# Constant products on TensorE in three stages of a small language model, and an input turn moved ahead of weight turns

### What is the reference?

```python
x = layernorm(token_and_window_features(ids) @ fus_w)      # (256, 256)
x = x + attention0(x)        # 16 heads of 16, causal, weights plus LoRA products
x = x + fp4_ffn(x_normed)    # below
x = x + attention1(norm(x))  # 16 heads of 64, full
for l in range(6):           # the tower
    x = x + local_attention(norm(x), l)
    x = x + gated_ffn(norm(x), l)

def fp4_quant_dequant(x):    # in blocks of 16 along the last dimension
    scale = max(abs(xb), -1) / 6
    q = GRID[searchsorted(MID, abs(xb / scale))] * sign(xb) * scale
def fp4_ffn(x):
    lin = lambda x, w: fp4_quant_dequant(x) @ fp4_quant_dequant(w).T
    return lin(silu(lin(x, w_gate)) * lin(x, w_up), w_down)     # 256 -> 704 -> 256
```

### What does the change do?

It adds constant products of 128 columns in the plain norm (12 of them, in a PSUM bank of their own) and in the first attention (11, into the bank of the values before these are written). In the feed-forward the two products of 256 columns ahead of the gate become seven of 128 columns between the weight turns. There the first half of the quantised input is turned after weight group 8 and copied out by ScalarE ahead of groups 9 to 11; ScalarE takes the magnitude of the second half of the input before group 11; and `gate` and `up` are issued by column half, so that the up's first column half comes ahead of the second input half's turn.

```diff
-def plain_norm(ph, norm):
+def plain_norm(ph, norm, warm_ps):
+        def fill(count):
+            keep_warm(pe, warm_ps[:, 0:P], norm.c["full"], norm.c["full"][:, :], count)
+
+        fill(4)
         norm.mean(pe, 0)
         norm.mean(pe, 1)
+        fill(3)
         norm.variance(pe, 0)
         norm.variance(pe, 1)
+        fill(2)
         norm.spread(pe, 0)
+        fill(2)
         norm.spread(pe, 1)
+        fill(1)
@@ first_attention
+        def fill(count):
+            keep_warm(pe, val_ps[:, 0:P], ident, mask[:, 0, 0:P], count)
-        turn_probs(0); turn_probs(1); lora_product(1); turn_probs(2); turn_probs(3); scores(1, 1); turn_probs(4); values(0, 0)
+        fill(5); turn_probs(0); fill(1); turn_probs(1); lora_product(1); turn_probs(2); turn_probs(3); fill(5); scores(1, 1); turn_probs(4); values(0, 0)
@@ quantised_feed_forward, TensorE (gate and up now take the column half c)
-            keep_warm(pe, bank, ident, raw[:, 0:S], count)
+            keep_warm(pe, bank, ident, raw[:, 0:bank.shape[-1]], count)
-        turn_weights(4, n_gate)
-        turn_weights(n_gate, n_up)
-        fill(gu_ps[:, 3, 0:S], 1)
+        for f in range(4, n_gate + 3):
+            turn_weights(f, f + 1)
+            fill(gu_ps[:, 3, 0:P], 1)
+        fill(gu_ps[:, 3, 0:P], 1)
         turn_xq(0)
-        fill(gu_ps[:, 3, 0:S], 1)
-        gate(0)
+        turn_weights(n_gate + 3, n_gate + 5)
+        fill(gu_ps[:, 3, 0:P], 1)
+        gate(0, 0)
+        turn_weights(n_gate + 5, n_up)
+        gate(0, 1)
+        up(0, 0)
         turn_xq(1)
-        up(0)
-        gate(1)
+        up(0, 1)
+        gate(1, 0)
+        gate(1, 1)
         turn_weights(n_up, n_up + 3)
-        up(1)
+        up(1, 0)
+        up(1, 1)
@@ quantised_feed_forward, ScalarE
-        keep_weights(n_gate, n_up)
+        keep_weights(n_gate, n_gate + 3)
         keep_xq(0)
+        keep_weights(n_gate + 3, n_gate + 5)
         measure_x(1)
+        keep_weights(n_gate + 5, n_up)
         silu_of(0, 0)
         silu_of(0, 1)
```

More of the change, by code:

```diff
@@ L1815, in turn_xq, with gate, up @@
             mm.then_inc(xq_turned, 1)
-        def gate(n):
+        def gate(n, c):
             pe.wait_ge(xq_kept, n + 1)
             pe.wait_ge(w_kept, n_gate)
[L1820 to L1826, removed]
-            pe.wait_ge(w_kept, n_up)
[L1828 to L1832, removed]
+            wait(pe, silu_ready, 2 * n + c - 1)
+            for k in range(KD):
+                mm = pe.matmul(gu_ps[:, c, 0:HF], xq_t[:, n, k, :], gate_t[:, k, c * HF:(c + 1) * HF], start=(k == 0), stop=(k == KD - 1))
+            mm.then_inc(gate_ready, 1)
+        def up(n, c):
+            pe.wait_ge(w_kept, n_up)
+            wait(pe, multiplied, 2 * n + c - 1)
+            for k in range(KD):
+                mm = pe.matmul(gu_ps[:, 2 + c, 0:HF], xq_t[:, n, k, :], up_t[:, k, c * HF:(c + 1) * HF], start=(k == 0), stop=(k == KD - 1))
+            mm.then_inc(up_ready, 1)
         def turn_h(n, i):
@@ L2158, in program @@
     norm4 = HalfNorm(norms, h, xr, lambda t: [(attn1.added, KD * (t + 1))], [stat_ps[:, 2, :], stat_ps[:, 0, :]], [stat_ps[:, 3, :], stat_ps[:, 1, :]])
-    plain_norm(last, norm4)
+    plain_norm(last, norm4, last.psum("warm_ps", [P, BANK]))
     def rotary_tables(pool):
```

### Where does the old version spend its time?

One profiled execution on the slowest core, in us unless ns is written; L12 is line 12 of the kernel. 1 busy time (PEld: TensorE's weight loads), 2 busy tenths in 40 slices (PEclk: granted clock), 3 DMA queues, 4 the chain that ended last, 5 costly groups with the idle time before them and its releaser, 6 DMA issues.

```text
span 533.9 us, 12025 instructions; the slowest of 8 cores (528.4 to 533.9 us)
## 1 busy us (share of the span) xinstructions
PE 516.5 (97%) x4372; PEld 396.2 (74%) x4372; DVE 367.7 (69%) x1249; ACT 318.2 (60%) x969; POOL 175.4 (33%) x211
## 2 busy tenths in 40 slices
PE   9988799999989999999999999999999999999996
PEld 7867668667754699657996589856996579865896
DVE  5798776557539963698538983589636994489833
ACT  2199444346725885377843796358852797348952
POOL 2434210100017710473106721258114741167200
PEclk9999999989999999998999999999999999999999
DMA  8960000900004065040832329050460509232000
GB/s 260 341 221 2 0 1 1 314 2 2 1 4 176 21 179 167 19 152 20 242 106 81 109 50 280 19 168 21 139 208 10 161 21 268 69 117 73 21 1 21
DMA packets 15640, 54.34 MB, mean 102 GB/s; under 512 B 9681, under 2 KB 10706, under 8 KB 13022
## 3 DMA queue, kind: packets, MB, share of 16 engines
q1 hardware_dynamic: 15259, 52.97, 32.7%
q10 hardware_dynamic: 323, 0.61, 0.4%
HBM read 50.17 MB, written 0.26 MB: 94 GB/s over the span
## 4 chain that ended last, share of the span: by engine, by line
PE 86%; DVE 6%; DMA 4%; issue 1%; POOL 1%; ACT 1%; SPq 0%; DVEq 0%; POOLq 0%; ACTq 0%
PE lay_proj_ps L938 6%; PE lay_proj_ps L926 6%; PE lay_turn_ps L1053 5%; PE lay_val_ps L999 5%; PE lay_score_ps L965 5%; PE lay_pt_ps L979 4%; PE lay_turn_ps L949 4%; PE lay_acc_ps L1012 4%; PE lay_proj_ps L1012 4%; PE lay_acc_ps L926 4%; PE lay_score_ps L926 4%; DMA tower_raw<-in_w_quant 3%; PE lay_proj_ps L1053 3%; PE lay_acc_ps L1061 3%; PE lay_proj_ps L1061 3%; PE middle_h_ps L645 2%
## 5 line engine op out<-in xcount | busy, mean ns | idle before, releaser
L1316 POOL TENSOR_TENSOR lay_rnorm<-lay_rnorm,expo 128x8 f32<-128x8 f32 x48 | 86.0, 1791 | 4.0
L1119 ACT ACTIVATE lay_probs<-lay_probs,lay_neg_max 128x128 f32<-128x128 f32 x192 | 74.3, 394 | 1.7 <-DVE lay_neg_max L1191 1.7
L1191 DVE CUSTOM_DVE_ANT_0 lay_probs<-lay_score_ps,local_mask,lay_rnorm 128x128 f32<-128x128 f32 x192 | 54.8, 348 | 5.7 <-PE lay_score_ps L965 5.7
L1320 POOL TENSOR_TENSOR lay_qk<-lay_qk,lay_rnorm 128x256 f32<-128x256 f32 x48 | 32.0, 667 | 55.6 <-DVE lay_qk L1237 54.5
L1215 DVE TENSOR_REDUCE lay_ssq<-lay_sq 128x8 f32<-128x512 f32 x48 | 32.7, 682 | 17.2 <-ACT lay_sq L1102 17.2
L1330 POOL TENSOR_TENSOR lay_rstd<-lay_var,expo 128x1 f32<-128x1 f32 x12 | 6.6, 550 | 104.3 <-DVE lay_var L1252 104.3
L1119 ACT ACTIVATION_READ_ACCUMULATOR lay_probs<-lay_probs,lay_neg_max 128x1 f32 x192 | 37.2, 194 | 0.0
L1199 DVE TENSOR_TENSOR lay_probs<-lay_probs,lay_inv_sum 128x512 f32<-128x512 f32 x48 | 34.2, 713 | 1.7
L949 PEld LDWEIGHTS lay_turn_ps<-start_consts,lay_qk 128*128 128x128 f32 x192 | 22.7, 141 | 17.0 <-issue 13.8
L938 PE MATMUL lay_proj_ps<-att,xr 128*128 128x512 f32 x72 | 34.6, 604 | 0.0
L926 PE MATMUL lay_proj_ps<-att,xr 128*128 128x512 f32 x72 | 34.6, 603 | 0.0
(11 more groups left out here) (321 smaller groups left out, 1288.6 us busy)
## 6 DMA issues: line engine op xcount, KB each, us to landing
att<-in_w SPq DMA_DIRECT2D x5, 3072.0 KB, 14.2
w_ff<-in_w_ff SPq DMA_DIRECT2D x6, 2176.0 KB, 8.8
att<-in_w SPq DMA_DIRECT2D x5, 1024.0 KB, 7.2
tower_l<-in_l_w SPq DMA_DIRECT2D x1, 4096.0 KB, 26.5
att<-in_w SPq DMA_DIRECT2D x1, 4096.0 KB, 15.7
lay_v_shift<-lay_v_sb SPq DMA_DIRECT2D x24, 128.0 KB, 2.4
tower_raw<-in_w_quant SPq DMA_DIRECT2D x1, 2240.0 KB, 16.1
tower_spare<-in_l_w SPq DMA_DIRECT2D x1, 1792.0 KB, 8.7
```

Source lines behind the costliest of these rows:

```text
L1119: act.activation(probs[:, b % SLOTS, u, j, :], probs[:, b % SLOTS, u, j, :], ACT.Exp, bias=neg_max[:, b % SLOTS, u, j:j + 1], scale=-1.0, ...
L1191: dve.tensor_tensor_reduce(probs[:, b % SLOTS, u, j, :], score_ps[:, j, u * P:(u + 1) * P], mask[:, t, :], rnorm[:, g, t, head:head + 1], ...
L1316: pool.tensor_tensor(rnorm[:, g, t, :], rnorm[:, g, t, :], expo[:, :], ALU.pow).then_inc(rnorm_ready.sem, 1)
```

### How fast was the old version?

| | before |
|---|---|
| time, median of 2 runs | 538.79 us (536.3 and 541.27) |
| profiled execution, its own time | 535.73 us |
| span, slowest core (core 0) | 533.9 us |
| spans of cores 0 to 7 | 533.9, 533.7, 528.4, 530.5, 530.2, 531.6, 530.0, 528.5 us |
| granted clock of cores 0 to 7 | 0.986, 0.988, 1.0, 0.997, 0.994, 0.994, 0.994, 1.0 |
| busy in core 0: PE, DVE, ACT, POOL | 97%, 69%, 60%, 33% |

### What was expected?

TensorE-bound stretches alternate with VectorE and ScalarE chains in which TensorE waits. Gain 2 less 0.6, about 1.5 us, plus perhaps 1 for the clock: 538.8 less 2.5 is 536.3; predicted 536.2 us, range 531.0 to 540.5.

### Did it help?

New time over old: 0.9935, so faster.

The kernel took 533.0 us (median of 40 runs) against 536.9 us before (39 runs, taken beside them): ratio 0.9935, interval 0.9913 to 0.9957. The profiled execution took 530.23 us, its slowest core (core 5) spanned 528.4 us.

A forecast was written before the change was run, and what follows sets the result against it.

The forecast's parts named there:

- The reordering: Feed-forward: gate and up run while VectorE still rounds; about 2 us back in core 0, 1 to 1.5 in core 2.
- The price of the constant products: Products pushing past TensorE's waits: 0.2 us lost in the first attention, 0.4 us around the norm behind the second attention.
- The clock: Whole kernel: perhaps 1 us more gained if the slowest core keeps its clock longer; no low clock to win back at the norm.

### Why was the prediction right in its sum and wrong in its shares?

The kernel gained 0.65% (0.9935, interval 0.9913 to 0.9957), 3.5 us on 536.9; 2.6 us were forecast (538.8 to 536.2), with the reordering as the larger part. The main cause is that the constant products keep TensorE at its full clock of 2.4 GHz through three stages in which it works with gaps; the reordering is the smaller part. On the same chip and against the same runs of the kernel before, the products put in alone took 3.1 ± 0.4 us off the span of the slowest of four cores and cut the clock lost per core from 3.8 to 0.3 us; the reordering alone took 0.9 ± 0.5 us off and left it at 3.7. That the sum came near is in part luck: the forecast put the reordering and the price of the products too high and the clock too low, and these errors cancel.

**The low clock and what it costs.** Before, the clock fell in or behind gapped stretches. In core 4 of the kernel before (windows of 2 us; the columns are length, busy of PE, PE's weight loads, DVE, ACT and POOL, granted clock, DMA):

```profile
64.00:66.00 2.00, 1.31 (x10) 1.01 (x11) 1.93 (x5) 1.29 (x4) 0.00 (x0) 1.00 0.00 0
66.00:68.00 2.00, 1.42 (x6) 0.98 (x5) 1.86 (x7) 0.99 (x3) 0.00 (x0) 0.68 0.00 0
68.00:70.00 2.00, 2.00 (x6) 1.28 (x6) 0.81 (x2) 1.11 (x3) 1.14 (x1) 0.50 0.00 0
70.00:72.00 2.00, 2.00 (x8) 1.30 (x7) 1.90 (x5) 1.32 (x2) 0.00 (x0) 0.97 0.00 0
```

TensorE had been busy 1.31 of 2 us, then, within 66 to 68 us, the clock went to half (1.2 GHz); it stayed there through the last weight turn and into the dense gate products, which begin at 69.48 us. The last three windows lose 0.64, 1.00 and 0.06 us of clock, 1.7 in all, which is 3.4 us at half clock; the feed-forward of the five cores with this drop took 1.2 to 1.4 us longer than in the three without. The Trainium skill, "TensorE: Matmul & The Clock Gate", section "HAM oscillation — how this bites in real kernels", tells of a like pattern, waits between bursts of products after which the next burst starts at the low clock, and reckons the penalty as the time at the low clock times a half. By that rule these 3.4 us would cost 1.7 us, an estimate; the trace has 1.2 to 1.4. That other engines set the pace in part of the stretch would explain the difference, but no run shows it.

**The reordering: forecast about 2 us in core 0, 1 to 1.5 in core 2, as VectorE's idle time before its long work would vanish and its own chain would set the start.** Core 0 got 2.3 us (feed-forward 41.43 to 39.15 us), of which some 1.4 was the clock; a core at full clock got 0.8 (39.99 to 39.22 in core 2). The forecast was too high for core 2 because VectorE idled less there than in core 0, where it waited 2.11 us for gate and up products that ran in part at half clock. In core 2 of the kernel before it idled 0.36 us for ScalarE's magnitude, and 0.73 us, in brackets, for the first up product:

```profile
72.41 0.52 DVE L2013 TENSOR_TENSOR qff_hid<-qff_silu,middle_gu_ps 128x352 f32<-128x352 f32 x1 [0.73 <-PE middle_gu_ps L1831]
```

That makes 1.09 us, and nearly all of it was won: VectorE started its long work 1.0 us earlier against the first attention (19.1 instead of 20.1 us behind its first add). But from there to the next stage it took 20.11 instead of 19.89 us, so 0.22 us was given back. The chains of waits show why. Core 2 before:

```profile
67.91 2.63 PE middle_gu_ps L1823 x8
70.54 0.22 PE middle_x_ps L1814 x2
70.76 2.37 PE middle_gu_ps L1831 x8
73.13 2.37 PE middle_gu_ps L1823 x8
...
76.92 2.41 PE middle_gu_ps L1831 x8
```

and core 5 after:

```profile
67.72 1.19 PE middle_gu_ps L1833 x4
68.91 0.20 PE middle_h_ps L1813
69.11 1.38 PE middle_gu_ps L1833 x4
70.49 1.18 PE middle_gu_ps L1840 x4
71.68 0.22 PE middle_x_ps L1825 x2
71.89 1.19 PE middle_gu_ps L1840 x4
73.08 2.37 PE middle_gu_ps L1833 x8
...
76.87 2.41 PE middle_gu_ps L1840 x8
```

From the first gate product to the last up product the chain after the change is TensorE's in all eight cores, with ScalarE's copies between. Before the change it was already so in six of them; only in cores 0 and 7 did it run through VectorE there (in core 0 from 72.78 to 80.78 us). So the two engines were nearly level, and VectorE's earlier start could win no more than TensorE's. In core 2, counted from the first attention's first add, the first gate product starts 1.06 us earlier (14.53 instead of 15.59 us) and the last block of up products 0.78 us earlier (23.83 instead of 24.61): the last weight turn of the up, 0.20 us, now stands between the gate products. This is the 0.8 us that a core at full clock gained.

**The price of the constant products: forecast 0.6 us, 0.2 in the first attention and 0.4 in the norm.** The norm lost 0.17 us (5.09 against 4.92), and with the products alone the feed-forward 0.2 us more; at full clock the products alone cost 0.4 us in all. In the first attention the stretch is within 0.14 us of before. Ahead of the norm's mean, four products of 0.22 us (0.88 in all) in a wait given as 0.70 us lost only 0.03 us: the first of them starts at 147.21 us, 0.20 us before VectorE's add at 147.41, and the mean at 148.10, so there was room for 0.86 us before. The norm's 0.17 us comes from the second spread, which two products push; the tower's first product starts 0.69 us behind the first scaling instead of 0.52.

**The clock: forecast "perhaps 1 us", measured 3.3. This is the step that failed, and with it the claim that the reordering is the larger part.** With the full change and the kernel before on one chip, the slowest of four cores gained 4.2 us, 0.8 of them at full clock and 3.3 by the clock; on the chip of the result, where 3.5 us were gained, the clock's share is by the same 0.8 an estimated 2.7. The forecast read one execution, in which no core had a low clock at the norm, as proof that there was nothing to win. With the norm's products taken out of the full change, two of four cores fell to half clock right behind the norm, at 1.6 us in the one worked out, and the mean lost clock was 2.1 us, where on the same chip all the constant products without the reordering had 0.3. A single profile shows where drops fell that time, not where they can fall; and since the time is that of the slowest of eight cores, a drop that hits a core now and then is paid almost every time: on the chip on which both were run, 13 of 140 cores ran at full clock before the change, 33 of 48 with it.

**Chance that was not the change's doing.** The profiled executions alone differ by 5.5 us in span (533.9 to 528.4), more than the change gives. Most of that is a second kind of low clock: 0.81 in cores 0 and 1 together, for 15 us in the second attention's products and again for 15 us in the tower, from 235 us on, both times with TensorE busy without a gap. The second attention took 57.75 us there against 55.17, and the tower 378.6 us against 376.0; that is 5.2 us in all, which core 1, spanning 533.7 us, paid with no halved clock anywhere. It comes back with the change: in two of the 41 executions with the change a whole die lay far lower, and of the other 39, 16 had a pair of neighbouring cores at a mean clock of 0.99 or below; their median is 535.2 us against 532.2 for the rest. So the constant products do not remove it; whether they make it rarer was not measured. The same page of the Trainium skill, section "Seeing it yourself", names a current limit that takes a whole die to 81% after a third core on it has started dense products. The level agrees with the trace's 0.81; the extent does not, as here cores 0 and 1 had it and cores 2 and 3 of the same die did not.

What stays open: with the reordering alone the feed-forward had no drop in any of eight cores, yet the total lost clock was as before, with drops behind the norm in four cores where the profile of before shows none. Whether a drop avoided in one stage makes one in the next more likely was not tried. Nor were the feed-forward's seven products run alone: since the reordering alone left no drop there, the full change may not need them.

### What carries over to other kernels?

Where TensorE works in short pieces between waits and a dense stage follows, a few constant products per wait are worth 1.2 to 1.6 us for each drop to half clock that they prevent, here at a price of 0 to 0.2 us per stage; put them before the wait, and only as many as end with it. Guard every such stage: each group of products protects its own alone, and with one unguarded stage the slowest of eight cores still pays. Read where the clock falls from all cores of several executions, and compare full-clock cores with full-clock cores to see what a reordering itself gives.

### What did the runs show of the hardware?

- The clock fell to half though no gap was long. In core 0 of the kernel before the longest idles of TensorE ahead of its drop in the feed-forward were 0.69 and 0.58 us; in the first attention of core 4 the longest, right at its drop, was 1.23 us.
- The gaps alone do not decide it, and neither does the program: the same instructions in the same order dropped in 5 of 8 cores in the feed-forward and left 3 at 1.00, and cores 1 and 2, without the drop, had the same idles of 0.69 and 0.58 us. What decides between cores is not shown.
- There are two kinds of low clock. One is short, 3.4 us at 0.50 in the kernel before, in single cores and behind gapped work; where constant products stood, no core had it. The other is 0.81, in the kernel before for 15 us at a time, in two cores at once, under dense work; it was seen with and without constant products.
